# One instruction block for attention, handover and experts, with the shared expert's weights kept in SBUF

### Which function is being tuned?

```python
# x: 2048 x 256, ctx: 1601 x 256
slots, Pn = layernorm(x), rmsnorm(ctx, input_norm_w)
k, v = Pn @ Wk.T, Pn @ Wv.T
for _ in range(3):
    q = rmsnorm(slots, slot_norm_w) @ Wq.T
    attn = softmax(q @ k.T / 16, axis=slots)
    attn = attn / (sum(attn, axis=ctx) + 1e-6)      # the reciprocal row sums
    slots = gru_cell(attn @ v, slots)
x = x + tanh(g_xattn) * slots
flat = layernorm(x)
out = swiglu(flat, shared_gate, shared_up, shared_down)       # DFF = 1024
probs = softmax(flat @ router_w.T)                  # 7 experts
weights, index = top_k(probs, 2), normalised
out = out + sum over the two chosen e of weight_e * swiglu(flat, gate[e], up[e], down[e])
return x + tanh(g_ffn) * out
```

### Which lines change?

Attention, handover and experts become functions that are called for each engine inside one block. In the last iteration of attention, loads of the shared expert's weights and their split lie between the last weighted sums and the first gates, and the handover's pieces lie between the last gates and the first expert steps. The handover takes the slots from `h_new` by transposes, where it multiplied the two parts by an identity. The shared expert's weights stay in a set of their own for units 0 to 6, whose activations stay in `h_hi`/`h_lo`; their results are added to the residual from PSUM, where they were stored to DRAM and read back. Routed weights come in pieces of 1024 columns with three buffers (before: 768 and four). The reciprocal row sums of attention are transposed, stored to DRAM and read back to all partitions, where diagonals were spread by matmuls. For the first 24 expert steps GpSimd makes the low part of the hidden activations. The router's logits come with tokens on the partitions.

```diff
@@ sizes, build_kernel
-PIECE = 768
+PIECE = 1024
-RAW = 4
+RAW = 3
-PLACES = UNITS * UW
+PLACES = (UNITS - HEAD) * UW
         prepare(nc, a, g)
+        shared_weights(nc, a, g)
+        handover(nc, a, g)
         attention(nc, g)
-        handover(nc, a, g)
         experts(nc, a, out, g)
+        with nc.Block() as block:
+            @block.sync
+            def _(sp):
+                g.attention.sync(sp)
+                g.shared.load_down(sp)
+                g.hand.load(sp)
+                g.experts.sync(sp)
+            @block.tensor
+            def _(pe):
+                g.attention.tensor(pe)
+                g.experts.tensor(pe)
...
@@ attention: TensorE
-            def spread_rinv(c, it):
-                pe.wait_ge(rdiag_done, it * NC + c + 1)
-                if c >= 2:
-                    pe.wait_ge(rinv_done, it * NC + c - 1)
-                nc.tensor.matmul(quad0[:, 3 - c % 2, :], ones[:], r_diag[:, c].rearrange("p a b -> p (a b)"),
-                                 start=True, stop=True).then_inc(rspread_pe, 1)
+        def turn_rinv(it):
+            pe.wait_ge(rinv_known, it + 1)
+            nc.tensor.transpose(quad0[0:NT, 3, 0:P], rinv_col[:], g.ident[:]).then_inc(rturn_pe, 1)
...
             product(1, 0, g.wih_hi, g.wih_lo, m_u, False, True).then_inc(r_pe, 1)
+            if it == FINAL and q in (2, 4, 6):
+                hand.rows(pe, q // 2 - 1)
+            if it == FINAL and q == 6:
+                hand.turn(pe, 0)
...
@@ attention: ScalarE (VectorE the same with shared.low)
+                if it == FINAL and t in (9, 11):
+                    shared.high(act, (t - 9) // 2)
...
+                if it == FINAL and t in (5, 9):
+                    shared.high(act, 2 + t // 9)
...
+                if it == FINAL and q in (1, 2):
+                    shared.high(act, 3 + q)
+                if it == FINAL and q == 6:
+                    hand.high_columns(act, 0)
@@ attention: SyncE
+    def sync(sp):
+        for it in range(ITERS):
+            if it == FINAL:
+                shared.load_up(sp)
+            sp.wait_ge(rinv_turned, it + 1)
...
+            sp.dma_start(rinv_dram.rearrange("(t p) -> t p", p=P), rinv_rows[:]).then_inc(rinv_stored, 16)
+            sp.wait_ge(rinv_stored, 16 * (it + 1))
+            for c in range(NC):
+                sp.dma_start(racc[:, c % 2, c // 2, :], rinv_dram[chunk(c)].partition_broadcast(P)
+                             ).then_inc(rinv_here[c], 16)
@@ attention: VectorE, after each gate of the last iteration
+        def after_gate(q):
+            if q in (1, 2):
+                shared.low(dve, 3 + q)
+            if q == 2:
+                hand.residual(dve, 0)
+            if q == 3:
+                hand.moments(dve, 0)
+                hand.variance(dve, 0, TPC)
+            if q == 4:
+                hand.residual(dve, 1)
+                hand.root_guess(dve, 0, TPC)
+                hand.root_steps(dve, 0, TPC, 3)
+            if q == 5:
+                hand.normalise(dve, 0)
+                hand.moments(dve, 1)
+            if q == 6:
+                hand.residual(dve, 2)
+                hand.low_columns(dve, 0)
@@ handover: functions, called from the two others (the rest of them keeps its arithmetic)
+    def rows(pe, c):
+        pe.wait_ge(att.h_done, (ITERS - 1) * NC * DH + DH * (c + 1))
...
+        for i in range(TPC):
+            for e in range(DH):
+                ins = nc.tensor.transpose(bank[:, i * D + e * P:i * D + (e + 1) * P],
+                                          att.h_new[:, c % 2, e, i * P:(i + 1) * P], g.ident[:])
+        ins.then_inc(hand.rows_pe, 1)
...
+    def logits(pe, c):
+        pe.wait_ge(hand.lo_done, NC)
+        for t in range(c * TPC, (c + 1) * TPC):
+            ts = slice(t * P, (t + 1) * P)
+            for e in range(DH):
+                nc.tensor.matmul(logits_of[:, t, :], g.h_hi[:, e, ts], g.rw[:, e, :], start=(e == 0), stop=False)
+                ins = nc.tensor.matmul(logits_of[:, t, 0:8], g.h_lo[:, e, ts], g.rw[:, e, 0:8], start=False,
+                                       stop=(e == DH - 1))
+        ins.then_inc(hand.logit_pe, 1)
@@ experts: SyncE
+        sp.sem_inc(stored, 16 * HEAD)
+        sp.wait_ge(hand.norm_done, NC)
+        sp.dma_start(rows(g.in_dram, UNITS - 1), g.xn[:, HEAD * TPU:NT, :]).then_inc(rows_stored, 16)
+        sp.wait_ge(units_known, 1)
+        sp.wait_ge(up_pe, (HEAD - 1) * FT)
+        for u in range(HEAD - 1, UNITS - 1):
...
@@ experts: TensorE, in the body of a step s
+                if s == 2:
+                    hand.rows(pe, 3)
+                if s in (9, 11, 13):
+                    hand.turn(pe, (s - 7) // 2)
+                if 16 <= s < 16 + NC:
+                    hand.logits(pe, s - 16)
+                if s == 27:
+                    count_tokens()
-                    if f == 5 and not (ends and v == 1 or begins and v == 0):
+                if f == 5 and not (ends and v == 1 or resident(n, v + 1)):
                     x_transposes(n, v + 1)
@@ experts: VectorE, in the body of a step s
+                if s < 0 or s > EARLY:
                     if k:
-                        low(dve, nc.vector, n, k - 1)
+                        low(n, k - 1)
...
+                if isinstance(n, int) and 1 <= 2 * n + v <= HEAD and f == LAG:
+                    add_shared(2 * n + v - 1, 2 * n + v - 1)
+                if s == 0:
+                    hand.moments(dve, 2)
+                if s == 3:
+                    hand.residual(dve, 3)
...
+                if s == 20:
+                    softmax_max()
...
+                if s == 34:
+                    shares()
@@ experts: GpSimd (EARLY = 24)
+        for k in range(EARLY):
+            pool.wait_ge(hi_done, k + 1)
+            nc.gpsimd.tensor_tensor(hid_lo[:, k % SPLITS], hid[:, k % HIDDEN], hid_hi[:, k % SPLITS].bitcast(F32),
+                                    ALU.subtract).then_inc(early_lo, 1)
         pool.wait_ge(g.cleared, 16 * (D // P))
+        pool.wait_ge(placed, 1)
+        for i in range(2 * NT):
+            scatter(i)
```

More of the change, by code:

```diff
@@ L74, in rsqrt, with rsqrt_steps @@
     nc.vector.tensor_scalar(y.bitcast(I32), i, -1.0, MAGIC, ALU.mult, ALU.add)
-    for _ in range(3):
+def rsqrt_steps(nc, dve, g, y, x, n, steps):
+    t, u = g.na[:, 0:n], g.nb[:, 0:n]
+    for _ in range(steps):
         dve.drain()
@@ L181, in build_kernel, with _ @@
         g.place, g.semaphores, g.tiny = place, semaphores, tiny
+        g.attention = Store()
         prepare(nc, a, g)
+        shared_weights(nc, a, g)
+        handover(nc, a, g)
         attention(nc, g)
-        handover(nc, a, g)
         experts(nc, a, out, g)
+        with nc.Block() as block:
[9 more added lines that the diff above has]
+                g.experts.tensor(pe)
+            @block.scalar
+            def _(act):
+                g.attention.scalar(act)
+                g.experts.scalar(act)
+            @block.vector
+            def _(dve):
+                g.attention.vector(dve)
+                g.experts.vector(dve)
+            @block.gpsimd
+            def _(pool):
+                g.attention.gpsimd(pool)
+                g.experts.gpsimd(pool)
 def prepare(nc, a, g):
@@ L470, in attention @@
 def attention(nc, g):
-    place = g.place
+    place, hand, shared = g.place, g.hand, g.shared
+    att = g.attention
+    FINAL = ITERS - 1
     h_hi, h_lo, rstd_all, k_hi, k_lo, v_hi, v_lo, ring_hi, ring_lo = (
@@ L489, in attention @@
     u_lo = [place(f"u_lo{c}", [P, DH, CW], F32R, u_at[c] + DH * CW * 4) for c in range(NC)]
-    r_diag = place("r_diag", [P, NC, TPC, P], F32, spot(0, 2))
+    rinv_rows = g.tiny("rinv_rows", [NT, P])
+    rinv_dram = nc.dram_tensor("rinv", (S,), F32).ap()
+    rinv_here = g.semaphores(*(f"rinv_here{c}" for c in range(NC)))
     t_r = place("t_r", [P, 2, CW], F32, spot(1, 6))
@@ new lines, in gpsimd, with u_low @@
+    def gpsimd(pool):
+        def u_low(c, it):
+            pool.wait_ge(u_hi_done, it * NC + c + 1)
+            for e in range(DH):
+                ins = nc.gpsimd.tensor_tensor(u_lo[c][:, e, :], u_f[c % 2][:, e, :],
+                                              u_hi[c][:, e, :].bitcast(F32), ALU.subtract)
+            ins.then_inc(u_lo_done, 1)
+        for it in range(ITERS):
+            u_low(0, it)
+            u_low(1, it)
+            for q in range(GRU):
+                c, j, p = q // DH, q % DH, q % 2
+                if q == 0:
+                    pool.wait_ge(pair_pe, it * PAIRS + PAIRS)
+                if q >= 2:
+                    pool.wait_ge(h_done, it * GRU + q - 1)
+                nc.gpsimd.tensor_tensor(h_half[p][:], h_hi[:, j, chunk(c)].bitcast(F32),
+                                        h_lo[:, j, chunk(c)].bitcast(F32), ALU.add)
+                pool.drain()
+                nc.gpsimd.tensor_scalar(h_half[p][:], h_half[p][:], 0.5, None, ALU.mult).then_inc(half_done, 1)
+                if q < 2:
+                    u_low(2 + q, it)
```

(206 more changed lines are left out.)

1670 lines of the change are left out of this document (753 added, 917 removed).

### What does the profiler show before the change?

The page is one execution under the profiler, slowest core; times in us unless marked ns, Lnnn a source line. Parts: engine busy times, 40 slices in busy tenths (PEclk is TensorE's granted clock), DMA queues, the critical chain, the costliest instruction groups (busy, mean ns, idle before and its releaser), DMA issues. The chain is left out here.

```text
span 1383.3 us, 22612 instructions
## 1 busy us (share of the span) xinstructions
PE 1295.2 (94%) x7828; PEld 1140.9 (82%) x7828; DVE 972.1 (70%) x1816; ACT 758.5 (55%) x1267; POOL 209.0 (15%) x196
## 2 busy tenths in 40 slices
PE   3799999999999999999999488999999999999993
PEld 3578777887877887787788478999999999999993
DVE  6647765667776566777545757887777777777776
ACT  4446644336664333766422254767666677676660
POOL 3200003510000430000152402700000000000036
PEclk9889999999999999999999589999999999999997
DMA  9100000000000000000000445967776776677656
GB/s 310 34 1 1 1 1 0 1 1 1 0 1 0 1 1 1 0 1 1 0 0 1 152 149 163 309 211 218 205 207 209 207 208 207 207 207 206 205 174 205
DMA packets 79222, 138.64 MB, mean 100 GB/s; under 512 B 7662, under 2 KB 45871, under 8 KB 79151
## 3 DMA queue, kind: packets, MB, share of 16 engines
q1 hardware_dynamic: 74942, 129.33, 31.0%
q0 software_dynamic: 3072, 8.39, 1.8%
q10 hardware_dynamic: 1136, 0.02, 0.0%
HBM read 115.95 MB, written 21.76 MB: 100 GB/s over the span
## 5 line engine op out<-in xcount | busy, mean ns | idle before, releaser
L93 PE MATMUL quad<-x_hi,w_hi 128*128 128x256 f32 x960 | 275.8, 287 | 7.3 <-DVE hid L1486 3.7
L95 PE MATMUL quad<-x_lo,w_hi 128*128 128x256 f32 x960 | 272.4, 284 | 0.0
L94 PE MATMUL quad<-x_hi,w_lo 128*128 128x256 f32 x960 | 272.3, 284 | 0.0
L991 DVE TENSOR_TENSOR w_lo<-w_raw,w_hi 128x768 fp32r<-128x768 f32 x232 | 221.3, 954 | 12.5 <-ACT w_hi L987 12.1
L987 ACT ACTIVATE w_hi<-w_raw 128x768 fp32r<-128x768 f32 x240 | 201.5, 840 | 19.9 <-DMA w_raw<-in_w 19.6
L93 PEld LDWEIGHTS quad<-x_hi,w_hi 128*128 128x128 f32 x960 | 184.8, 193 | 9.5 <-DVE hid L1486 5.3
L94 PEld LDWEIGHTS quad<-x_hi,w_lo 128*128 128x128 f32 x960 | 184.9, 193 | 0.0
L95 PEld LDWEIGHTS quad<-x_lo,w_hi 128*128 128x128 f32 x960 | 184.7, 192 | 0.0
L1427 ACT ACTIVATE act_g<-quad 128x256 f32<-128x256 f32 x240 | 92.1, 384 | 158.5 <-PE quad L95 158.3
L1486 DVE TENSOR_TENSOR hid<-act_g,quad 128x256 f32<-128x256 f32 x240 | 100.8, 420 | 107.5 <-PE quad L95 105.7
L822 DVE TENSOR_TENSOR ring_lo<-E,ring_hi 128x512 fp32r<-128x512 f32 (+1 forms) x156 | 106.6, 722 | 45.1 <-ACT ring_hi L704 45.1
(11 more groups left out here) (238 smaller groups left out, 2608.9 us busy)
## 6 DMA issues: line engine op xcount, KB each, us to landing
w_raw<-in_w SPq DMA_DIRECT2D x240, 384.0 KB, 3.8
expert_out<-y_rows SPq DMA_DIRECT2D x29, 256.0 KB, 2.3
ex_rows<-expert_in SPq DMA_DIRECT2D x28, 256.0 KB, 4.5
expert_in<-zeros SPq DMA_DIRECT2D x2, 2816.0 KB, 21.3
x_rows<-in_x SPq DMA_DIRECT2D x4, 512.0 KB, 5.7
x<-in_x SPq DMA_DIRECT2D x4, 512.0 KB, 5.6
expert_in<-xn SPq DMA_DIRECT2D x8, 256.0 KB, 2.5
out<-x SPq DMA_DIRECT2D x16, 128.0 KB, 2.6
```

Of the source, the lines that this page charges most:

```text
L93: nc.tensor.matmul(dst, w_hi, m_hi, start=start, stop=False)
L94: nc.tensor.matmul(dst, w_lo, m_hi, start=False, stop=False)
L95: return nc.tensor.matmul(dst, w_hi, m_lo, start=False, stop=stop)
L991: ops.tensor_tensor(g.w_lo[w][:, cols], raw, g.w_hi[w][:, cols].bitcast(F32), ALU.subtract).then_inc(g.w_split[k], 1)
```

### How long did it take before?

| | us |
|---|---|
| median of 3 runs (lowest to highest) | 1383.92 (1382.39 to 1385.2) |
| profiled execution, its own time | 1385.14 |
| span of the profile | 1383.3 |
| busy: TensorE matmul, VectorE, ScalarE, GpSimd | 1295.2, 972.1, 758.5, 209.0 |

### Did it help?

The edit saved 4.2% of the run time.

| | before | after |
|---|---|---|
| median, us (lowest to highest) | 1384.35 (1382.39 to 1385.2) | 1325.74 (1323.46 to 1326.36) |
| span of the profile, us | 1383.3 | 1323.9 |
| mean granted clock | 0.966 | 0.979 |
| TensorE matmul busy, us | 1295.2 | 1258.8 |

The ratio is 0.9576 (95% interval 0.9559 to 0.9592): 58.6 us less, where 50.5 us were forecast. Landmarks in the two traces show where the span became shorter. The first is the start of the last `h_hi x whh_hi` matmul, the second the start of the first expert matmul, the third the end of the last matmul.

The account below looks back on a forecast made before the run. TensorE was taken to bound the kernel except at the handover between attention and experts. Savings of 45 + 10.5 + 3 us less 8 us for new waits gave 50.5 us, so 1333 us, range 1318 to 1352 us.

Parts of the forecast that it names:

- the hole goes, TensorE's own share stays: Handover from attention to experts: of 67 us excess only 22 us of TensorE's transposes, router matmuls and token count stay; 45 us saved.
- thin first steps: First expert steps after the handover, where TensorE was busy only 16.81 of 20.60 us and 30.17 of 34.00 us.
- term for the reciprocals: Attention: spreads of the reciprocal row sums, 11.3 us in all, become three small transposes; 10.5 us saved.
- term for the kept weights: Expert units: seven of thirty load no weights and five fewer are transposed; 3 us saved.
- allowance for new waits: 8 us set against the savings: router chains on VectorE, late first load of an expert's weights, reciprocals' way through DRAM.
- first term: Handover between attention and experts: vector work spread between gates and expert steps saves 45 us.
- way to the other side: Expert units: ScalarE waits some 3 us for weights in each of 23, first steps stall on GpSimd; about 1390 us; slower 0.05.

### Why was the prediction right?

**The main cause is the handover.** The time fell from 1384.35 to 1325.74 us, for the most part because TensorE no longer stands between the last gates and the first expert step. From the start of the last gates' last `h_hi x whh_hi` matmul to the first expert matmul it took 52.2 us before and takes 2.1 us after. With the handover's vector work, and the transposes that depend on it, put back between them the kernel took 1348.1 us, 22.3 us more; with the input rows loaded late as well 1354.3 us, and with the shared weights loaded and split there too 1364.7 us.

**The step "the hole goes, TensorE's own share stays" held.** The forecast read 67 us of excess from the last gate to the end of the thin first steps and left 22 us for transposes, router matmuls and the count of tokens: 45 us. The trace shows where they went. From the end of the last gate matmul to the transposes of the first routed unit it took 183.2 us and takes 129.9. Of these 53.3 us, 28.3 us are idle time of TensorE (29.5 us before, 1.2 after), and 13.9 us are its own products with an identity, which ran at a clock of 0.50 and for which transposes stand now; the rest is smaller, expert matmuls at a low clock above all (4.8 us). So the hole was only in part VectorE's chain, and how much of the gain is owed to the cheaper way to rows was not run. What was left for TensorE was mis-sized: counted to the start of the next matmul, the router's 64 matmuls took 7 us (7.7 forecast), the 64 transposes 6.7 us (9.6) and the count of tokens 3.9 us (5): 17.6 us and not 22.

**The term for the reciprocals** was 10.5 us, from 11.3 us of TensorE's busy time. With the spreads by matmul put back the kernel took 1334.3 us, 8.6 us more, and the last gates came 11.6 us later. The measurement is too coarse to correct the term.

**The term for the kept weights left out what they do for the handover.** It priced only TensorE's transposes, 3 us; the 20 transposes that are gone had held TensorE for 1.8 us. With the splits of the first units put back as work without effect the kernel took 1333.6 us, 7.9 us more. The forecast had not seen that the scatters behind the router are a chain of their own: 32 of them on GpSimd, 40 us, must end before the first routed unit's rows can be loaded. The extra work made them start some 3 us later, counted from the first expert matmul, and last 48.6 us, and TensorE stood 7.1 us for the rows. These 7.9 us do not come on top of the first term. They are a condition of it: that term let the thin first steps go whole, and they go only while the scatters end in time.

**The allowance for new waits was about right:** 8 us forecast. In the trace after the change TensorE lacks 1.6 us at the last gates and 3.5 us at 880 to 900 us, where the first routed expert's weights are loaded late (ScalarE waits for them there, and VectorE's work for TensorE stands behind them), and loses about 1.6 us more to a clock of 0.59 from 895 to 899 us. The reciprocals' way through DRAM (1.3 us to store, 3.9 us to read back) cost VectorE 0.9 us of waiting in three iterations.

**No term stood for the routed units.** Each takes 17.41 us instead of 17.71 with the same matmuls, 6.3 us in all by the trace. With the 4.4 us by which TensorE's own share was put too high, this is more than the 8.1 us by which the forecast fell short; what the other terms gave back was not measured one by one, so that the sum came this close is partly luck. Why a routed unit became shorter stays open.

**Of the way to the other side one half came, without its price.** It was that three buffers of 1024 columns make ScalarE wait some 3 us for weights in every routed unit. From 900 to 1290 us, some 22 units, ScalarE did wait:

```profile
ACT b_hi L1069 <- DMA w_raw<-in_w: 16.8, 19, 1.5
ACT a_hi L1069 <- DMA w_raw<-in_w: 16.6, 18, 1.4
```

This is 33.4 us, 1.5 us per unit, where in the steady stretch before it did not wait for weights at all. But TensorE was busy for 390 of the 390 us, so the waits cost nothing. The other half, first steps that stall on GpSimd's low parts, did not come, and no use of these low parts was measured either: with them on VectorE the kernel took 1325.9 us against 1325.7.

### What carries over to other kernels?

Look for stretches where the bounding engine is half busy at a low granted clock, and split them into its idle time and its own work: here 52.2 us became 2.1 us, partly because vector work moved into steps that had room, partly because the engine's own work in the hole became cheaper. Ask next which chain off that engine becomes the limit when the hole is closed; here it was 32 scatters, one every 1.3 us, and VectorE and ScalarE work that seemed free cost 7.9 us through it. Do not put work on GpSimd beside a chain of small VectorE instructions with two inputs in SBUF, or with a tensor and a constant: each of them took as long as a GpSimd pass here.

### What did the runs show of the hardware?

VectorE's small instructions with both inputs in SBUF, or a tensor and a constant, alternated with GpSimd's passes: 2.22 us each instead of 0.17 while GpSimd subtracted 128 x 1024 pieces, 1.69 us beside 128 x 768 pieces, and 0.18 us at once when GpSimd stopped. The residual, whose first input is in PSUM, took 1.28 us beside GpSimd's passes before the change and 1.27 to 1.28 us without them, with the handover's vector work put back between gates and experts; the moments took 1.40 to 1.41 us per four in both.

The Trainium skill's page "SBUF — State Buffer", section "Who interferes with whom", calls this "an exclusive lock": a VectorE instruction with two SBUF inputs contends with a GpSimd instruction that reads SBUF, one in a two-port mode with GpSimd at large, and whoever issues first has the shared pair of ports for the whole instruction. The trace agrees, down to the PSUM-fed residual that was not held (1.28 us). What the trace adds is the price for a chain: five instructions of 0.17 us cost five GpSimd passes, 11.1 us.

The opposite direction showed too: with VectorE's splits, and ScalarE's copies, beside them, GpSimd's scatters took 1.11 us (median) instead of 0.96 us.
